# An attention and state-space kernel: the third and fourth K rotations, their copies, Q's low part and two V turns placed among the products with V

### Which function is being tuned?

```python
q = (layernorm(x) @ wq)          # 128 x 4096: 32 heads of 128
k = (ctx @ wk)                   # 2048 x 1024: 8 heads of 128
v = (ctx @ wv)                   # 2048 x 1024: 8 heads of 128
q = apply_rope(q, pos);  k = apply_rope(k, pos)
scores = q @ k.T / sqrt(128)     # per head, 128 x 2048
attn = softmax(scores + mask)
x = x + (attn @ v) @ wo
x = x + mamba2(layernorm(x))     # not touched
x = x + dequantized_linear(layernorm(x))   # not touched
```

### What does the change do?

The third widening buffers used in the loop move from the rotation's space to that of the next group's K weights (`pt_hi_third` under `wk_hi`, `pt_lo_third` under `wk_lo` and `wk_raw`), and the load of those weights waits for step 14 of the products. Behind the second K rotation both engines go straight to the widening copies; rotations three and four, their copies, Q's low part and the copies of V's blocks 0 and 1 are placed between the steps. TensorE turns V block 0 after step 9 (before: 10) and V block 1 after step 12 (before: behind V block 3's projection). The slots of `rope_b` that V's copies use are exchanged.

```diff
-VALUE_TURN = 10
+VALUE_TURN = 9
@@ buffers
+        pt_hi_third = sb("pt_hi_third", [P, 512], F32R, under_weights)   # over wk_hi
+        pt_lo_third = sb("pt_lo_third", [P, 512], F32R, under_weights)   # over wk_lo, wk_raw
+        pt_hi = [pt_hi_01[:, 0, :], pt_hi_01[:, 1, :], pt_hi_third[:, :]]
+        pt_lo = [pt_lo_01[:, 0, :], pt_lo_01[:, 1, :], pt_lo_third[:, :]]
@@ sync engine
-                sp.wait_ge(s["kproj_ready"], KB * g)
+                reload_mask(g - 2)
+                sp.wait_ge(s["pv_step"], KT * (g - 1) - 1)
                 sp.dma_start(wk_raw[:, :, :], wk[g]).then_inc(s["wk_in"], 16)
-                reload_mask(g - 2)
@@ TensorE: attend, and the loop
                     if u == VALUE_TURN:
                         transpose_v_block(g + 1, 0)
+                    if u == VALUE_TURN + 3:
+                        transpose_v_block(g + 1, 1)
                 project_v_block(g + 1, 3)
...
                 attend(g)
-                transpose_v_block(g + 1, 1)
                 project_out(g)
@@ ScalarE: q_and_k_high, turned_high_parts, v_copy
                 k_high(g, 1)
-                k_high(g, 2)
-                k_high(g, 3)
...
                     if u == 2:
-                        act.wait_ge(s["k_lo_ready"], KB * (g + 2))
+                        act.wait_ge(s["kproj_ready"], KB * (g + 2))
...
+                    if u == 2:
+                        k_high(g + 1, 2)
+                    if u == 4:
+                        v_copy(g + 1, 0)
+                    if u == 7:
+                        k_high(g + 1, 3)
+                    if u == HALF_STEPS:
+                        v_copy(g + 1, 1)
                     if u == HALF_STEPS + 2:
                         attn_high(g, 0)
-                    if u == VALUE_TURN + 2:
+                    if u == VALUE_TURN + 3:
                         v_high(g + 1, 0)
-                v_copy(g + 1, 1)
...
-                act.wait_ge(s["vproj_ready"], KB * g + max(b, 2 * (b % 2)) + 1)
-                act.wait_ge(s["krope_add"], KB * g + KB)
-                if b == 1:
-                    act.wait_ge(s["pv_step"], KT * g - 1)
+                act.wait_ge(s["vproj_ready"], KB * g + b + 1)
+                act.wait_ge(s["krope_add"], KB * g + (KB - 1 if b == 0 else KB))
...
                 q_and_k_high(g + 1)
-                v_copy(g + 1, 0)
                 turned_high_parts(g)
@@ VectorE: q_and_k, turned_low_parts
                 k_rotate(g, 1)
-                k_rotate(g, 2)
-                q_low(g)
-                k_rotate(g, 3)
...
+                    if u == 2:
+                        dve.wait_ge(s["kproj_ready"], KB * (g + 2))
...
+                    if u == 2:
+                        k_rotate(g + 1, 2)
+                        dve.wait_ge(s["k_lo_ready"], KB * (g + 1) + 2)
+                    if 3 <= u <= 6:
+                        k_rotate_part(g + 1, 3, u - 3)
+                    if u == 7:
+                        q_low(g + 1)
@@ GpSimd
-                pool.wait_ge(s["pv_step"], KT * g - 2)
+                pool.wait_ge(s["pv_step"], KT * g - 1)
                 split_wk(g + 1)
```

More of the change, by code:

```diff
@@ L134, in build @@
         rope_b = sb("rope_b", [P, 2, 512], F32, attn)
-        pt_hi = [pt_hi_01[:, 0, :], pt_hi_01[:, 1, :], pt_hi_2[:, :]]
-        pt_lo = [pt_lo_01[:, 0, :], pt_lo_01[:, 1, :], pt_lo_2[:, :]]
+        last_pt_hi = [pt_hi_01[:, 0, :], pt_hi_01[:, 1, :], pt_hi_2[:, :]]
+        last_pt_lo = [pt_lo_01[:, 0, :], pt_lo_01[:, 1, :], pt_lo_2[:, :]]
         wqo_hi = sb("wqo_hi", [P, KC, 512], F32R, attn)
+        under_weights = ExitStack()
+        pt_hi_third = sb("pt_hi_third", [P, 512], F32R, under_weights)
+        under_weights.close()
         wk_hi = sb("wk_hi", [P, KC, DH], F32R, attn)
@@ L145, in build @@
         arriving.close()
+        under_weights = ExitStack()
+        pt_lo_third = sb("pt_lo_third", [P, 512], F32R, under_weights)
+        under_weights.close()
         wk_lo = sb("wk_lo", [P, KC, DH], F32R, attn)
@@ L560, in transpose_v_block @@
                     else:
-                        last = pe.transpose(dst.bitcast(F32R), rope_b_r[:, b % 2, t * P:(t + 1) * P], ident_r[:, :])
+                        last = pe.transpose(dst.bitcast(F32R), rope_b_r[:, (b + 1) % 2, t * P:(t + 1) * P], ident_r[:, :])
                 last.then_inc(s["vT_mm"], 1)
@@ L632, in last_values @@
                     last = pairs(last_pv_bank[pair][:, 0:DM // 2], v_hi[:, tile, :], v_lo[:, tile, :],
-                                 pt_hi[u % 3][:, cols], pt_lo[u % 3][:, cols], tile == 0, tile == KT - 1)
+                                 last_pt_hi[u % 3][:, cols], last_pt_lo[u % 3][:, cols], tile == 0,
+                                 tile == KT - 1)
                 if step == HALF_STEPS - 1:
@@ L939, in turned_high_parts @@
                             .then_inc(s["inverse_ready"], 1)
+                    if u == 2:
[6 more added lines that the diff above has]
+                        v_copy(g + 1, 1)
                     if u == HALF_STEPS + 2:
                         attn_high(g, 0)
-                    if u == VALUE_TURN + 2:
+                    if u == VALUE_TURN + 3:
                         v_high(g + 1, 0)
-                v_copy(g + 1, 1)
             def v_copy(g, b):
-                act.wait_ge(s["vproj_ready"], KB * g + max(b, 2 * (b % 2)) + 1)
-                act.wait_ge(s["krope_add"], KB * g + KB)
-                if b == 1:
-                    act.wait_ge(s["pv_step"], KT * g - 1)
+                act.wait_ge(s["vproj_ready"], KB * g + b + 1)
+                act.wait_ge(s["krope_add"], KB * g + (KB - 1 if b == 0 else KB))
                 if b >= 2:
                     act.wait_ge(s["vT_mm"], KB * g + b - 1)
-                act.activation(rope_b[:, b % 2, :], v_bank[b][:, :], ACT.Copy).then_inc(s["v_copied"], 1)
+                act.activation(rope_b[:, (b + 1) % 2, :], v_bank[b][:, :], ACT.Copy).then_inc(s["v_copied"], 1)
             def v_high(g, b):
@@ L997, in last_pt_high @@
                     act.wait_ge(s["pT_mm"], u + 1)
-                    act.activation(pt_hi[u % 3], ring_b[(u + 1) % 2][:, :], ACT.Copy).then_inc(s["pt_hi_ready"], 1)
+                    act.activation(last_pt_hi[u % 3], ring_b[(u + 1) % 2][:, :], ACT.Copy).then_inc(s["pt_hi_ready"], 1)
                     if u == LAST_SPREAD:
@@ L1044, in _ @@
             act.wait_ge(s["krope_add"], KB)
-            act.activation(rope_b[:, 1, :], first_v_bank[KB - 1][:, :], ACT.Copy).then_inc(s["v_copied"], 1)
+            act.activation(rope_b[:, 0, :], first_v_bank[KB - 1][:, :], ACT.Copy).then_inc(s["v_copied"], 1)
             v_high(0, 2)
@@ L1212, in layer_norm, with k_rotate_part @@
                     .then_inc(s["xn_ready"], 1)
+            def k_rotate_part(g, b, part):
+                blk, slot = slice(b * 512, (b + 1) * 512), (b + 1) % 2
+                if part == 0:
+                    dve.tensor_tensor(rope_a[:, slot, :], ring_a[b][:, :], cos_k[:, blk], ALU.mult)
+                elif part == 1:
+                    dve.tensor_tensor(rope_b[0:64, slot, :], ring_a[b][64:128, :], sin_k[64:128, blk], ALU.mult)
+                elif part == 2:
+                    dve.tensor_tensor(rope_b[64:128, slot, :], ring_a[b][0:64, :], sin_k[0:64, blk], ALU.mult)\
+                        .then_inc(s["krope_mul"], 1)
+                else:
+                    dve.wait_ge(s["krope_mul"], KB * g + b + 1)
+                    dve.tensor_tensor(rope_a[:, slot, :], rope_a[:, slot, :], rope_b[:, slot, :], ALU.add)\
+                        .then_inc(s["krope_add"], 1)
             def k_rotate(g, b):
-                blk, slot = slice(b * 512, (b + 1) * 512), (b + 1) % 2
                 dve.wait_ge(s["kproj_ready"], KB * g + b + 1)
@@ L1225, in k_rotate @@
                     dve.wait_ge(s["k_lo_ready"], KB * g + b - 1)
[L1226 to L1232, removed]
+                for part in range(4):
+                    k_rotate_part(g, b, part)
             def q_rotate(g):
@@ L1378, in turned_low_parts, with last_low_parts @@
                         v_low(g + 1, 0)
-            def last_pt_low():
+            def last_low_parts():
                 for t in range(KT):
                     dve.wait_ge(s["pt_hi_ready"], KT * (G - 1) + t + 1)
-                    dve.tensor_tensor(pt_lo[t % 3], ring_b[(t + 1) % 2][:, :], pt_hi[t % 3].bitcast(F32), ALU.subtract)\
+                    dve.tensor_tensor(last_pt_lo[t % 3], ring_b[(t + 1) % 2][:, :], last_pt_hi[t % 3].bitcast(F32),
+                                      ALU.subtract)\
                         .then_inc(s["pt_lo_ready"], 1)
@@ L1473, in _ @@
             mask_scores(G - 1)
-            last_pt_low()
+            last_low_parts()
             last_scale_out(1)
```

### Where does the old version spend its time?

How to read it: one execution, slowest core, us unless ns; L and a number is a source line. 1 busy time by engine, 2 the same in 40 slices (tenths; PEclk the granted TensorE clock), 3 DMA queues, 4 the chain that set the end, 5 groups by cost and what they waited for, 6 DMA issues and landing times.

```text
span 709.4 us, 12397 instructions
## 1 busy us (share of the span) xinstructions
PE 662.6 (93%) x3951; PEld 583.3 (82%) x3951; DVE 579.3 (82%) x1186; ACT 444.9 (63%) x640; POOL 343.3 (48%) x187
## 2 busy tenths in 40 slices
PE   8999699699799969969979996999999999999997
PEld 6888688698598868869859886899988999999987
DVE  5999579769939957976993995787997999999996
ACT  4475659359366665935936665473876676767672
POOL 2355233522713523352271352210289878888883
PEclk9999899999989989999998998999999999999999
DMA  8619526923912952691391295492649887878630
GB/s 307 274 31 230 141 74 154 216 65 93 228 59 74 235 135 74 152 217 61 91 231 60 74 223 132 170 365 90 216 176 367 358 341 297 329 296 345 230 132 16
DMA packets 137781, 130.47 MB, mean 184 GB/s; under 512 B 119200, under 2 KB 120352, under 8 KB 128032
## 3 DMA queue, kind: packets, MB, share of 16 engines
q1 hardware_dynamic: 137760, 130.21, 59.9%
HBM read 100.51 MB, written 0.33 MB: 142 GB/s over the span
## 4 chain that ended last, share of the span: by engine, by line
PE 54%; ACT 13%; POOL 13%; issue 9%; DMA 6%; DVE 5%; SPq 0%; ACTq 0%; DVEq 0%; POOLq 0%
PE bank L459 13%; PE bank L460 12%; PE bank L461 12%; PE bank L716 10%; ACT probs L916 8%; POOL wqo_lo L1718 7%; DMA wqo_raw<-in_wq 4%; POOL k_lo L1704 4%; PE bank L828 3%; ACT high L921 2%; DMA ctx_raw<-in_ctx_t 2%; PE bank L561 1%; DVE rope_a L1231 1%; DVE rope_b L1228 1%; DVE rope_b L1227 1%
## 5 line engine op out<-in xcount | busy, mean ns | idle before, releaser
L459 PE MATMUL bank<-pt_hi,v_hi 128*128 128x256 f32 x256 | 81.0, 316 | 37.3 <-ACT pt_hi L933 37.3
L1704 POOL TENSOR_TENSOR k_lo<-rope_a,k_hi 128x512 fp32r<-128x512 f32 x32 | 53.5, 1679 | 111.1 <-ACT k_hi L902 111.1
L459 PEld LDWEIGHTS bank<-pt_hi,v_hi 128*128 128x128 f32 x256 | 55.3, 216 | 40.3 <-ACT pt_hi L933 40.2
L1370 DVE CAST pt_lo<-halves 128x512 fp32r<-128x512 f16 x112 | 47.0, 425 | 47.4 <-PE bank L461 47.4
L1289 DVE CUSTOM_DVE_ANT_0 probs<-bank,mask_sb 128x512 f32<-128x512 f32 x128 | 80.9, 686 | 0.0
L933 ACT ACTIVATE pt_hi<-halves 128x512 fp32r<-128x512 f16 x112 | 68.2, 628 | 16.3 <-PE bank L461 13.1
L460 PE MATMUL bank<-pt_lo,v_hi 128*128 128x256 f32 x256 | 78.2, 305 | 0.0
L461 PE MATMUL bank<-pt_hi,v_lo 128*128 128x256 f32 x256 | 77.9, 304 | 0.0
L1764 POOL TENSOR_TENSOR w_out_lo<-w_out_sb,w_out_hi 128x2048 fp32r<-128x2048 f32 x16 | 73.5, 4594 | 5.2 <-ACT w_out_hi L1109 5.2
L1769 POOL TENSOR_TENSOR w_gate_lo<-w_gate_sb,w_gate_hi 128x2048 fp32r<-128x2048 f32 x14 | 64.7, 4620 | 15.2 <-ACT w_gate_hi L1101 15.2
L902 ACT ACTIVATE k_hi<-rope_a 128x512 fp32r<-128x512 f32 x32 | 20.1, 628 | 82.4 <-DVE rope_a L1231 82.4
(11 more groups left out here) (228 smaller groups left out, 1905.8 us busy)
## 6 DMA issues: line engine op xcount, KB each, us to landing
w_hs_sb<-in_w_hs SPq DMA_DIRECT2D x16, 1024.0 KB, 4.9
w_out_sb<-in_w_out SPq DMA_DIRECT2D x16, 1024.0 KB, 6.5
w_gate_sb<-in_w_gate SPq DMA_DIRECT2D x16, 1024.0 KB, 4.8
wqo_raw<-in_wq SPq DMA_DIRECT2D x8, 1024.0 KB, 4.8
mask_sb<-in_mask SPq DMA_DIRECT2D x8, 1024.0 KB, 4.8
wqo_raw<-in_wo SPq DMA_DIRECT2D x8, 1024.0 KB, 6.0
decay<-decay_rows SPq DMA_DIRECT2D x16, 512.0 KB, 6.9
ctx_raw<-in_ctx_t SPq DMA_DIRECT2D x3, 1024.0 KB, 11.6
```

Source lines behind the costliest of these rows:

```text
L459: pe.matmul(dst, left_hi, right_hi, start=first, stop=False)
L1704: pool.tensor_tensor(k_lo[:, blk], rope_a[:, (b + 1) % 2, :], k_hi[:, blk].bitcast(F32), ALU.subtract)\
```

### How fast was the old version?

| | |
|---|---|
| time of the profiled execution | 711.87 us |
| its span in the profile | 709.4 us |
| busy: PE, DVE, ACT, POOL | 662.6, 579.3, 444.9, 343.3 us |
| one pass of the loop (first masked score to the next pass's first, 217.69 to 276.76) | 59.07 us |
| in that pass: last matmul of V block 2 starts | 249.22 us |
| products with V: first matmul starts, last one starts | 254.94, 268.54 us |
| first pair's second-stage DMA transposes issued (x2) | 238.18 to 242.76 us |
| second pair's (x2) | 247.29 to 251.90 us |
| from issue to landing of such a transpose (median) | 4.6 us |
| VectorE: second, third, fourth K rotation begin | 243.17, 246.12, 250.40 us |
| one rotation, four operations on 128x512 or 64x512 | 2.8 to 3.0 us |
| Q's low part, V's low part on VectorE (each) | 0.68 us |
| GpSimd: low parts of K blocks 1 and 2 | start 248.56 us, 2.96 us for both |

### What happened to the run time?

New time over old: 0.983, so faster.

The changed kernel takes 699.44 us (median of four runs, 699.30 to 700.07) against 711.88 us for the kernel before in the same comparison: a ratio of 0.983, 95% interval 0.981 to 0.985. It is 1.7% faster, by 12.4 us, where 41 us were forecast; 699.44 us lies outside the range of 663 to 686 us.

What follows compares the result with a forecast made beforehand. TensorE was taken to bound the loop: 5.3 us of hole plus 1.7 us of slow clock, 7.0 us a pass, less 1.1 us of stalls, net 5.9 us; seven passes give 41 us, so 671 us, range 663 to 686 us.

Steps and rivals of the forecast that it cites:

- the give-back: Product stage: 1.1 us of stalls a pass from VectorE's and ScalarE's added work, set against a gross gain of 7.0 us.
- the hole: TensorE's idle time between V block 2 and the first widened tile: 5.3 us a pass, 37.3 us in all, to vanish.
- the data are there in time: First pair's transposes land by about 247, before TensorE is free at 249.6; step 8's pair at about 254.4, just in time.
- the weights load does no harm: The moved load of weights has more than ten microseconds to spare.
- near 250.5: Among the products' first steps: from 246.9 us, VectorE's step-2 copy and a 2.8 us rotation end near 250.5.
- 1.1 us of stalls a pass: TensorE's waits within the products: step 7 widened at about 255.2 but wanted at 254.6; 1.1 us counted a pass.
- too short for the clock to fall: In the products, the 1.1 us of stalls a pass would not lower TensorE's granted clock.
- The 1.7 us a pass: Products after the hole: 18 matmuls at half clock take 0.213 us each against 0.12; avoiding this gains 1.7 us.
- The rival of the prediction: Stalls keep the clock at 0.50 through the products, ending near 270.6 against 268.7; about 723 us; chance of slower 0.04.

### Why was the prediction wrong: the direction held, the size of the give-back did not?

**The main cause.** The change gained 12.4 us and not 41 us because it moved VectorE's fp16-to-fp32 casts to times at which GpSimd is subtracting. A cast that takes 0.43 us alone took 1.42 to 1.52 us when a GpSimd subtraction was under way at its start: five of sixteen in each of the seven passes, three of them ahead of the third K rotation, and step 3 of the products hangs on that rotation. VectorE's busy time rose from 579.3 to 612.3 us for the same work. With GpSimd's work beside the casts left out (two heads of Wo's low part and three blocks of K's made over 8 columns instead of 512), the changed kernel took 666.27 us, and the kernel before with the same work left out 704.16 us: the change is then worth 37.9 us, so 25.5 us of its gain went to this contention, give or take some 3 us.

**Right: the hole goes.** The prediction took TensorE's 5.3 us of idle time ahead of the products to vanish, as two K copies would no longer stand in front of ScalarE's first tile. In the changed kernel the products start at 244.41 us, directly behind V block 2, in all passes.

**Right: the data are there in time, and the weights load does no harm.** No wait of TensorE for a transpose or for K's weights appears in the changed kernel.

**Wrong: VectorE's step-2 cast and the third rotation end "near 250.5", 0.9 us behind the start of the products.** The term used 0.43 us a cast, the mean of 112 casts in the kernel before. That mean was measured where the casts stood, behind the fourth rotation, when GpSimd was idle or started just after them. In their new place GpSimd makes the low part of Wo (7.7 us) and of K's second block. The rotation ended 3.8 us behind the start of the products (248.21 against 244.41), not 0.9. GpSimd's work was in the prediction's sum nowhere. The trace of the kernel before shows it at work without a break from 239.00 to 251.52 us, right across the window from 246.2 us to which the casts were moved; its timeline of GpSimd:

```profile
239.00 2.10 POOL L1704 TENSOR_TENSOR k_lo<-rope_a,k_hi 128x512 fp32r<-128x512 f32 x1 [11.54 <-ACT k_hi L902]
241.06 7.55 POOL L1718 TENSOR_TENSOR wqo_lo<-wqo_raw,wqo_hi 128x512 fp32r<-128x512 f32 x4
248.56 2.96 POOL L1704 TENSOR_TENSOR k_lo<-rope_a,k_hi 128x512 fp32r<-128x512 f32 x2
```

**Wrong: "1.1 us of stalls a pass".** The forecast's own times give 0.6 us of it, at step 7, and show no working for the rest. Measured were 26.4 us of waits in seven passes, 3.8 us each, 2.7 of them before step 3. With GpSimd's work left out the product stage took 13.36 us, against the 13.2 us that the forecast amounts to (11.5 us of matmuls, 0.6 us for both turns, 1.1 us of stalls): it came close for casts of 0.43 us. With GpSimd it took 18.04 us.

**Wrong with it: "too short for the clock to fall".** The stall was 2.7 us and the clock fell to 0.50, for 3.3 us in the pass looked at, and in six passes of seven. But that cost nothing here: the pass without a dip had a product stage of 18.05 us, the six with one 18.01 to 18.05 us, as VectorE set the pace in all. The 1.7 us a pass that the forecast counted as gained from the clock shortened nothing as long as VectorE limited the stage.

**The rival of the prediction**, half clock through all the products and 723 us, did not come: the clock recovered at 254.5 us, behind sixteen slow matmuls in the pass looked at.

**What the list of waits seemed to say.** It names ScalarE's high part of step 3 for 19.1 us. Moving ScalarE's K copy out of its way left the kernel at 699.14 us and the waits, 24.0 us in all, with VectorE. Both were late by one cause. Letting ScalarE, idle for 4.8 us there, make the first three low parts, so that VectorE's three casts no longer meet GpSimd, took the full kernel to 675.51 us.

**Who held whom up.** In the changed kernel all 35 casts that started inside a GpSimd subtraction ended 0.28 or 0.29 us behind it. By the Trainium skill, page "SBUF — State Buffer", section "Who interferes with whom", a VectorE copy or cast can enter a mode that uses a port pair shared with GpSimd, whichever engine issues first holds it for its whole instruction, and the other fully blocks. The traces agree where GpSimd came first. Where VectorE came first they show a smaller loss: in the kernel before, a cast at 253.90 took 0.41 us, and the GpSimd subtraction that started 0.06 us later took 1.47 us against 1.28 us where it was the first, 0.19 us more although the cast had 0.35 us left.

```profile
253.90 0.41 DVE L1370 CAST pt_lo<-halves 128x512 fp32r<-128x512 f16 x1
253.96 1.47 POOL L1704 TENSOR_TENSOR k_lo<-rope_a,k_hi 128x512 fp32r<-128x512 f32 x1 [2.44 <-ACT k_hi L902]
```

The first product of a rotation, with one input in PSUM, took 0.68 us at 238.15 in the changed kernel, beside GpSimd, and 0.68 us at 245.41, when GpSimd had ended. The same page of the Trainium skill says that a VectorE instruction with at most one SBUF input outside those modes does not contend, and the traces agree here too.

### What carries over to other kernels?

The length of an instruction in a profile holds for the neighbours it had there. Before moving VectorE copies or casts, lay GpSimd's timeline over the window they move to, and let each cast that starts inside a GpSimd subtraction last until that one's end (here 0.28 us more). A minimum and a maximum far apart on one line of one shape (410 and 1520 ns) showed the overlap here. The list of waits did not, as the blocked instruction counts as busy. When two engines feed the same matmul, the name in the list of waits is only the later of the two; follow both back to where they join.

### What did the runs show of the hardware that was not expected?

- A cast from fp16 to fp32 of 128x512 elements takes 0.43 us alone and up to 1.52 us when it starts behind a GpSimd subtraction; started with 0.65 us of that left, it took 0.93 us (236.78, GpSimd's instruction ending at 237.43, in the kernel with the low parts on ScalarE).
- ScalarE's widening copies of the same shape stayed at 0.61 to 0.63 us beside the same GpSimd work.
- The last operation of a rotation, both of whose inputs lie in SBUF, took 0.92 us at 240.26 in the changed kernel, beside GpSimd, and 0.69 us at 247.52, when GpSimd was idle.
- A 2.7 us stall of TensorE was followed by half clock in six passes of seven, and by none in the seventh, with the same stall (2.74 us). Waits of up to 0.99 us in the kernel with the low parts on ScalarE left the clock at 1.00.
